# The order of slices and token tiles in a gated network's second product

**Profile.** The page is one execution under the profiler, slowest core; times in us unless marked ns, Lnnn a source line. Parts: engine busy times, 40 slices in busy tenths (PEclk is TensorE's granted clock), DMA queues, the critical chain, the costliest instruction groups (busy, mean ns, idle before and its releaser), DMA issues.

```text
span 2325.1 us, 33438 instructions
## 1 busy us (share of the span) xinstructions
PE 2156.8 (93%) x11786; PEld 821.7 (35%) x11786; DVE 1745.8 (75%) x3313; ACT 1210.6 (52%) x1353; POOL 304.8 (13%) x467
## 2 busy tenths in 40 slices
PE   4859999999989999999999889589999999999998
PEld 2532333333333333333333345323333333333365
DVE  6459888887677998898887557588888888886221
ACT  1323566665544666666664443116666666666411
POOL 2431114212222000000000013210000000002000
PEclk8977999999999999999999999869999999999999
DMA  7885031403004205014001303225005022000000
GB/s 210 193 264 74 2 55 21 67 10 47 22 26 78 33 2 74 1 19 57 2 2 73 59 25 109 81 74 68 2 1 74 1 32 44 28 16 2 1 18 18
DMA packets 96975, 115.37 MB, mean 50 GB/s; under 512 B 11872, under 2 KB 80371, under 8 KB 96435
## 3 DMA queue, kind: packets, MB, share of 16 engines
q1 hardware_dynamic: 95730, 110.37, 23.2%
q0 software_dynamic: 1088, 2.89, 0.5%
HBM read 70.43 MB, written 43.06 MB: 49 GB/s over the span
## 4 chain that ended last, share of the span: by engine, by line
PE 80%; DVE 13%; issue 2%; DMA 2%; ACT 1%; SPq 1%; POOL 1%; DVEq 0%; POOLq 0%; ACTq 0%
PE ps L1379 22%; PE ps L1357 20%; PE ps L1419 18%; DVE mxb L1810 8%; PE ps L1290 4%; PE ps L1539 4%; PE ps L1548 2%; PE ps L1297 1%; PE ps L1239 1%; PE ps L1486 1%; PE ps L1389 1%; PE ps L1280 1%; PE ps L1247 1%; DMA scr_v<-arena 1%; PE ps L1291 1%
## 5 line engine op out<-in xcount | busy, mean ns | idle before, releaser
L1810 DVE TENSOR_REDUCE mxb<-ps 128x1 f32<-128x512 f32 (+4 forms) x2304 | 1356.6, 647 | 141.2 <-PE ps L1357 117.0
L1077 ACT ACTIVATE arena<-ps 128x1024 f32<-128x1024 f32 (+4 forms) x1152 | 1076.9, 985 | 702.8 <-PE ps L1419 701.1
L1357 PE MATMUL ps<-arena 96*128 96x512 bf16 (+2 forms) x2688 | 778.1, 347 | 42.7 <-DVE mxb L1810 28.2
L1419 PE MATMUL ps<-arena 99*128 99x512 bf16 (+3 forms) x2304 | 645.7, 374 | 8.0 <-DMA arena<-scr_m 7.1
L1379 PE MATMUL ps<-arena 128*32 128x512 f32 (+4 forms) x4608 | 599.4, 592 | 2.9 <-POOL arena L922 1.7
L1357 PEld LDWEIGHTS ps<-arena 96*128 96x128 bf16 x2688 | 216.8, 98 | 643.5 <-issue 519.2
L1419 PEld LDWEIGHTS ps<-arena 99*128 99x128 bf16 (+1 forms) x2304 | 213.7, 99 | 245.2 <-ACT arena L1077 33.9
L860 POOL CAST mparts<-mneg 16x128 bf16<-16x128 f32 x48 | 13.4, 279 | 1165.0 <-DVE mneg L1824 1155.0
L1379 PEld LDWEIGHTS ps<-arena 128*32 128x32 f32 (+1 forms) x4608 | 91.1, 108 | 200.0 <-issue 172.1
L829 POOL TENSOR_TENSOR rs<-ve,mhalf 128x4 f32<-128x4 f32 (+1 forms) x34 | 35.2, 1035 | 433.3 <-DVE ve L1719 267.6
L1539 PE MATMUL ps<-xT,arena 128*128 128x512 f32 x192 | 83.2, 593 | 0.0
(11 more groups left out here) (222 smaller groups left out, 1309.2 us busy)
## 6 DMA issues: line engine op xcount, KB each, us to landing
arena<-scr_k SPq DMA_DIRECT2D x72, 256.0 KB, 8.8
arena<-scr_q SPq DMA_DIRECT2D x60, 256.0 KB, 13.2
scr_v<-arena SPq DMA_DIRECT2D x12, 1024.0 KB, 5.6
arena<-scr_v SPq DMA_DIRECT2D x12, 1024.0 KB, 17.9
scr_k<-arena SPq DMA_DIRECT2D x36, 256.0 KB, 3.2
scr_q<-arena SPq DMA_DIRECT2D x36, 256.0 KB, 2.3
arena<-scr_q SPq DMA_DIRECT2D x48, 64.0 KB, 2.4
scr_m<-mparts SPq DMA_DIRECT2D x144, 4.0 KB, 1.4
```

The source lines that it names most:

```text
L1077: act.activation(probs[2 * (s % 2) + pair][0:kn, :, c0:CH], ps[0:kn, 2 * pair:2 * pair + 2, c0:CH], ACT.Exp, scale=scales[plan.units[u][0] ...
L1357: mm = pe.matmul(ps[:, b, at:at + n], sq[0:QROWS, j, q0:q0 + P], sk[0:QROWS, j, kb * CH:kb * CH + n], start=True, stop=not masked)
L1419: mm = pe.matmul(ps[0:kn, j, c0:CH], sk[0:QROWS + 3, j, kt * P:kt * P + kn], sq[0:QROWS + 3, j, qc * CH + c0:qc * CH + CH], start=True, st ...
L1810: dve.tensor_reduce(dst, ps[:, b, 0:nj * n].rearrange("p (j n) -> p j n", j=nj), AX.X, ALU.max).then_inc(ring_free, 1)
```

**Timings so far.**

| | us |
|---|---|
| median of 3 executions | 2324.06 |
| lowest to highest | 2323.35 to 2325.08 |
| profiled execution, its own time | 2327.15 |
| profiled execution, span of the trace | 2325.1 |
| TensorE matmul busy, whole span | 2156.8 (93%) |
| VectorE busy | 1745.8 (75%) |
| ScalarE busy | 1210.6 (52%) |
| L1539 in the chain that ended last | 4% of the span |
| L1548 in the chain that ended last | 2% of the span |

**Reference program.**

```python
wg, wu, wd = (w.astype(x.dtype) / 127 for w in (w_gate, w_up, w_down))
gate = jnp.einsum('bsd,hd->bsh', x, wg)      # 256 -> 768
up   = jnp.einsum('bsd,hd->bsh', x, wu)
h    = jax.nn.silu(gate) * up
return jnp.einsum('bsh,dh->bsd', h, wd)      # 768 -> 256
...
x = x + jnp.tanh(g_ffn[1]) * ffn(_layernorm(x), ...)
```

**Modification.** The second product starts once five slices are gated. It sums slices 0 to 4 for token tile 0, then for tile 2, waits for the sixth slice, adds it to tiles 0 and 2, and then does tiles 1 and 3 whole.

```diff
-                pe.wait_ge(sem("up_done"), START + c * 6 + 6)
+                most, last_f = range(FF // P - 1), FF // P - 1
+                pe.wait_ge(sem("up_done"), START + c * 6 + last_f)
                 pe.wait_ge(sem("down_done"), START + c)
-                for r in range(R):
-                    for f in range(FF // P):
-                        mm = pe.matmul(ps[:, 6 + r // 2, (r % 2) * E:(r % 2) * E + E], hT[:, f, r * P:(r + 1) * P],
-                                       wd[:, f, :], start=(f == 0), stop=(f == FF // P - 1))
+                for r, f in ([(r, f) for r in (0, 2) for f in most] + [(r, last_f) for r in (0, 2)]
+                             + [(r, f) for r in (1, 3) for f in range(FF // P)]):
+                    if (r, f) == (0, last_f):
+                        pe.wait_ge(sem("up_done"), START + c * 6 + last_f + 1)
+                    mm = pe.matmul(ps[:, 6 + r // 2, (r % 2) * E:(r % 2) * E + E], hT[:, f, r * P:(r + 1) * P],
+                                   wd[:, f, :], start=(f == 0), stop=(f == last_f))
                 mm.then_inc(sem("mm_B3"), 1)
```

**Forecast.** The prediction took TensorE to bound the feed-forward stage, idle only ahead of the second product. Removing that idle time, with nothing charged for the added wait, gave 2324.06 - 3.5 = 2320.5 us, range 2318.9 to 2322.4 us.

**After the run.** The edit hardly moved the run time (-0.16%).

| | before | after |
|---|---|---|
| median of 22 executions each, us | 2326.01 | 2322.26 |
| lowest to highest, us | 2321.25 to 2332.23 | 2316.72 to 2327.85 |
| profiled execution, span of its trace, us | 2325.1 | 2325.0 |

The ratio of after to before is 0.9984, with a 95% interval from 0.9977 to 0.9991: faster by 0.16%, or between 2.1 and 5.3 us of 2326.01 us. The 22 executions of before were run for this comparison; the three of the first table are among them.

What follows compares the result with a forecast made beforehand.

Steps and rivals of the forecast that it cites:

- What bounds the stage, and that nothing waits behind it: Feed-forward network, 2188 us to end: TensorE bounds it; VectorE's final addition and the output store only move earlier.
- The size of the gain: Ahead of the second product, four chunks: all four gaps go, 3.5 us of TensorE idle time saved.
- three stops of about 0.7 us and one of 1.5 us: TensorE idle ahead of the second product: 0.69 us in a middle chunk, 1.48 us in the last; together 3.5 us.
- Ten matmuls before the sixth slice is asked for, 2.2 us: Second product: ten matmuls at 10.62 / 48 = 0.22 us take 2.2 us, more than the longest gap of 1.48 us.
- The way to slower: Second product: five bank changes per chunk and the new wait each expose a 0.19 us weight load; 3.8 us, giving 2324.4 us.
- The time: Whole kernel: 2320.5 us, 0.15% less than 2324.06 us; within 0.2% given 0.85.

**Why the prediction held in time and missed in two steps.**

The main cause is shown: TensorE was the engine that set the end of the network, it stopped once per chunk until the sixth slice was gated, and starting the second product after five slices takes those four stops away. From its first matmul to the end of its last addition the network went from 132.51 to 127.98 us. With the new order kept but all six slices awaited again, it took 132.51 us once more, and the whole kernel at 1.0009 [1.0000, 1.0017] of the time before; with the change it took 0.9984 [0.9977, 0.9991] of it.

- **What bounds the stage, and that nothing waits behind it: right.** The prediction put the whole gain on the 3.5 us that TensorE stood still ahead of the second product. All of it went, and the final addition and the store simply moved earlier.
- **The size of the gain: 3.5 us predicted for the stage, 4.53 us measured in it.** The step that failed is that three stops of about 0.7 us and one of 1.5 us are worth their recorded idle time. Each stop was worth about 0.26 us more, four times about 1.0 us. With the early start in the last chunk alone, a stop recorded as 1.48 us gave back 1.75 us. The last chunk shows where the rest hides. The last matmul record of the first product is shown as 0.593 us long, while the 48 records of that product in a chunk take 20.60 us, one every 0.429 us; the 0.16 us between is covered when the next matmul follows at once, and counts as busy when TensorE then stops. And the second product itself took 10.63 us after a stop and 10.52 us without one. Nearly all of these 0.11 us lie in its first record, 0.48 us long after a stop and 0.38 us without one; the first weight load, which without a stop starts 0.43 us ahead of it beside the first product, then starts only together with it. That this load is what lengthens the record is read from these times and was not tested by itself. The sum of the two parts is also what the length of the network shows. In the Trainium skill, "TensorE: Matmul & The Clock Gate", section "Step-by-step: what each phase is for", the drain of one matmul overlaps the filling of the next, and the next weights load while the current matmul runs; the 0.16 and 0.11 us of this trace agree with that in kind. "Perfetto Trace Analysis", section "Tensor Engine Instruction (MATMUL, LD_WEIGHTS)", also in the Trainium skill, says that the profiler estimates a matmul's end rather than observing it. By that, the 0.16 us is as good as that estimate.
- **Ten matmuls before the sixth slice is asked for, 2.2 us: wrong by a factor of two, harmlessly.** The prediction divided by the 48 records that a chunk's second product leaves, but the code issues 24 matmuls, each of which leaves two records. Ten take 4.4 us. The conclusion, that the sixth slice is ready in time, needed only the longest delay to be covered, and even five do that: with the early start kept and the tiles taken in their old order the network took the same 127.98 us. The interleaving of two tiles is thus not what brought the gain; the later wait is.
- **The way to slower, bank changes and the new wait laying weight loads open for 3.8 us in all: did not happen.** With the new order, its five bank changes per chunk and the second wait kept, but no early start, the network lasted 132.51 us, as long as before the change; with the early start TensorE shows no idle time at all ahead of the second product.
- **The time.** 0.15% less was predicted and 0.16% less measured. That the two lie so close is partly luck: the sum left out 1.0 us of the stage's gain, and the medians, which differ by 3.75 us, show less than the stage's 4.53 us. The 2322.26 us measured lie 0.14 us below the upper end of the predicted range (2318.9 to 2322.4 us), as the kernel before now took 2326.01 us and not the 2324.06 us that the sum started from. The 4.53 us are 0.19% of the whole, inside the measured interval; how much of the difference between 0.19% and 0.16% is scatter is not settled, since executions of one kernel spread over 11 us with the clock granted in earlier stages. Compared at equal mean granted clock with the 23 executions of the kernel before that were timed beside the experiments, those of the changed kernel are 2.7 to 6.3 us shorter (by medians) at each of the six levels from 0.958 to 0.963, 4.4 us in the mean; as the two sets were not timed together, this suggests that scatter hid part of the gain and does not show it.

**What to carry to other kernels.**

When an accumulation waits for the last of several inputs, let it begin with those that are there and put the wait before the first use of the last one; to see how much work must lie ahead of that wait, compare the longest recorded delay with the time of the instructions as issued, and count the issues in the code and not the records in the trace. In this network, where TensorE was otherwise never idle, a stop cost 0.26 us more than its recorded idle time. A gain of some tenths of a per cent is read from the length of its stage, between two events of the chain that ended last, and then from medians of many executions.

**What the runs showed of the hardware.**

- A float32 matmul of the second product left two matmul records and two weight loads of 0.19 us each: 24 issued a chunk, 48 recorded, with 128 x 256 outputs 0.44 us for the pair. The float32 transposes left one record each, 8 issued and 8 recorded in a chunk.
- A stop of TensorE between two products cost 0.26 us more than its recorded idle time: 1.48 us recorded gave back 1.75 us, and 2.0 us recorded in three stops 2.78 us.
- At a granted clock of 1.00 throughout, the network lasted 132.51 us in two kernels and 127.98 us in two others, equal to 0.01 us, while whole executions of one kernel differed by 11 us (2316.72 to 2327.85 us) and moved with their mean granted clock between 0.958 and 0.963. Within that scatter the change looked like nothing at all in a single pair of traces (2325.1 and 2325.0 us).
